# GpSimd does the scale and offset of the second layernorm's tiles, behind two VectorE operations a tile

**Profile.** How to read it: one execution, slowest core, us unless ns; L and a number is a source line. 1 busy time by engine, 2 the same in 40 slices (tenths; PEclk the granted TensorE clock), 3 DMA queues, 4 the chain that set the end, 5 groups by cost and what they waited for, 6 DMA issues and landing times.

```text
span 4920.7 us, 103719 instructions; the slowest of 8 cores (4891.5 to 4920.7 us)
## 1 busy us (share of the span) xinstructions
PE 4464.7 (91%) x37679; PEld 2079.4 (42%) x38304; DVE 2241.6 (46%) x3965; ACT 2988.8 (61%) x3716; POOL 421.0 (9%) x864
## 2 busy tenths in 40 slices
PE   6889998899899989999999999899999999888888
PEld 2334444444444444444444444444444444333333
DVE  4531134353625364463525354644435454656453
ACT  2238988776667667585768567676768575314311
POOL 1000001010101001010101010000001010101100
PEclk9999998999999999999999999999999999999999
DMA  7976553657574554634443635534443636343354
GB/s 153 157 157 147 141 160 121 171 153 182 167 191 136 175 172 137 209 129 149 135 157 129 217 122 179 177 128 152 131 154 131 221 128 192 111 150 117 127 186 164
DMA packets 288022, 764.23 MB, mean 155 GB/s; under 512 B 33584, under 2 KB 82736, under 8 KB 286512
## 3 DMA queue, kind: packets, MB, share of 16 engines
q1 hardware_dynamic: 256368, 638.92, 42.0%
q0 software_dynamic: 31168, 118.64, 10.2%
HBM read 716.55 MB, written 137.49 MB: 174 GB/s over the span
## 4 chain that ended last, share of the span: by engine, by line
PE 68%; ACT 12%; issue 8%; DVE 6%; DMA 5%; DVEq 0%; SPq 0%; POOL 0%; another core or an unknown queue 0%; ACTq 0%; POOLq 0%
PE pF L938 18%; PE pF L952 11%; PE pO L773 9%; PE pS L742 9%; ACT MP L1295 7%; PE pF L869 4%; PE pF L863 2%; PE pF L828 2%; PE pF L802 2%; PE pO L790 2%; DMA Mxr<-R 2%; ACT Mgel L1286 1%; PE pS L1522 1%; PE pS L754 1%; DMA Pxsp<-xT 1%
## 5 line engine op out<-in xcount | busy, mean ns | idle before, releaser
L1295 ACT ACTIVATE MP<-pS 128x1024 bf16<-128x1024 f32 x2048 | 1976.6, 1030 | 883.3 <-PE pS L744 866.8
L938 PE MATMUL pF<-Mhw,Mwr 128*128 128x512 bf16 x5394 | 1285.4, 384 | 52.0 <-DVE Mu L1226 9.7
L742 PE MATMUL pS<-MQ,MKT 64*128 64x512 bf16 x2048 | 687.9, 385 | 117.2 <-ACT MP L1295 89.2
L938 PEld LDWEIGHTS pF<-Mhw,Mwr 128*128 128x128 bf16 x5632 | 523.6, 99 | 629.8 <-issue 89.8
L773 PEld LDWEIGHTS pO<-MV,MP 128*128 128x128 bf16 x16384 | 571.6, 98 | 405.2 <-issue 403.1
L773 PE MATMUL pO<-MV,MP 128*128 128x65 bf16 x16384 | 726.2, 195 | 1.2 <-ACT MP L1295 1.0
L744 PE MATMUL pS<-MQ,MKT 64*128 64x512 bf16 x2048 | 693.0, 387 | 0.0
L952 PE MATMUL pF<-Mu,Mwr 128*128 128x512 bf16 x2704 | 619.7, 380 | 14.4 <-DVE Mu L1226 5.9
L1226 DVE SCALAR_TENSOR_TENSOR Mu<-pF,b1t,Mgel 128x512 bf16<-128x512 f32 x352 | 262.8, 750 | 369.5 <-PE pF L938 368.0
L742 PEld LDWEIGHTS pS<-MQ,MKT 64*128 64x128 bf16 x2048 | 146.1, 94 | 592.5 <-issue 577.6
L1220 DVE COPY Mgel<-pF 128x512 f32<-128x512 f32 x352 | 242.8, 691 | 334.0 <-PE pF L938 329.5
(11 more groups left out here) (130 smaller groups left out, 3983.8 us busy)
## 6 DMA issues: line engine op xcount, KB each, us to landing
Mwr<-wsc SPq DMA_DIRECT2D x512, 512.0 KB, 4.3
Mwr<-wsc SPq DMA_DIRECT2D x256, 352.0 KB, 4.2
MV<-vd SPq DMA_DIRECT2D x128, 520.0 KB, 6.4
MKT<-ktd SPq DMA_DIRECT2D x128, 512.0 KB, 4.7
wsc<-wall POOLq DMA_DIRECT2D x64, 512.0 KB, 7.6
zs<-Mz POOLq DMA_DIRECT2D x128, 256.0 KB, 3.4
Mxr<-zs SPq DMA_DIRECT2D x128, 256.0 KB, 5.4
Pxsp<-xT SPq DMA_DIRECT2D x8, 2048.0 KB, 16.2
```

Source lines behind the costliest of these rows:

```text
L742: pe.matmul(S[:, 0:512], K[0:64, i * 128:(i + 1) * 128], Q[0:64, hh * 512:(hh + 1) * 512], start=True, stop=True, tile_position=(0, 0))
L938: x = pe.matmul(self.f_bank(e + (0,))[:, :], slot[:, c0:c0 + 128], hw[:, c * 512:(c + 1) * 512], start=c == 0, stop=c == 7)
L1295: a.activation(P[:, :], S[:, :], AF.Exp, scale=0.125).then_inc(self.s_exp, 1)
```

**Starting point.**

| | us |
|---|---|
| median of three runs | 5076.77 |
| lowest and highest of the three | 4953.78, 5290.52 |
| the profiled execution's own time | 4922.24 |
| its span on the slowest core | 4920.7 |
| spans of the other cores | 4891.5 to 4920.7 |

**Reference program.**

```python
def layer(x, ...):                       # twice, the second block of the kernel
    h = shift_token(x); q, k, v = split(h @ wqkv, 3)
    q, k = rotary_xpos(l2norm(q) * qs, l2norm(k) * ksc)
    x = x + local_attention(q, k, v) @ wo          # windows of 512
    h = shift_token(x)                             # from here: the second layernorm
    h = (h - h.mean(-1)) / sqrt(h.var(-1) + 1e-5) * lg + lb
    a, g = split(h @ w1 + b1, 2)
    return x + (a * gelu(g)) @ w2 + b2

x = x + global_attention(layernorm(x))             # 16 heads of 64, 4096 tokens
x = x + two_layers(layernorm(x))
```

**Patch.** The first two operations of a `zn` tile stay on VectorE; the third, with its scale and offset by columns and its store as bf16, goes to GpSimd. A new semaphore tells GpSimd that a tile is ready, and `s_h2` now counts tiles and not jobs: VectorE waits for it before it writes a buffer of `tl` again, `w1g` waits for all eight, and the rotary piece, which uses the same buffers, waits for them too. Two constants of the planner change, and with them the order of the pieces.

```diff
-           'ltr': 0.5, 'wo': 1.8, 'zst': 2.3, 'zn': 2.2, 'w1g': 0.75, ...
+           'ltr': 0.5, 'wo': 1.8, 'zst': 2.3, 'zn': 1.5, 'w1g': 0.75, ...
...
         if kind == 'w1g' and e[3] == 0:
-            return d['zn', w, l, 7]
+            return d['zn', w, l, 7] + 1.4
...
         if kind == 'w1g' and j == 0:
-            pe.wait_ge(self.s_h2, PLAN.job(w, l) + 1)
+            pe.wait_ge(self.s_h2, 8 * PLAN.job(w, l) + 8)
...
         if pc == 0:
             v.wait_ge(self.s_tab, 64 * (PLAN.job(w, l) + 1))
+            if n:
+                v.wait_ge(self.s_h2, 2 * n)
             own.sync()
...
     def zn_v(self, v, own, e):
         _, w, l, c = e
-        t = self.tl[c % 2]
+        t, n = self.tl[c % 2], 8 * PLAN.job(w, l) + c
         own.sync()
+        if c >= 2:
+            v.wait_ge(self.s_h2, n - 1)
         own.sig(v.tensor_tensor(t[:, :], self.shifted(c), self.mean[:, :], op=ALU.subtract))
         if c == 0:
             v.wait_ge(self.s_A, 2 * PLAN.ln['zst', w, l] + 2)
         own.sync()
-        own.sig(v.tensor_tensor(t[:, :], t[:, :], self.A[:, :], op=ALU.mult))
-        own.sync()
-        x = v.tensor_scalar(self.hw(w, l)[:, c * 512:(c + 1) * 512], t[:, :], self.lgc[l][:, c:c + 1],
-                            self.lbc[l][:, c:c + 1], op0=ALU.mult, op1=ALU.add)
-        if c < 7:
-            own.sig(x)
-        else:
-            x.then_inc(self.s_h2, 1)
-            v.wait_ge(self.s_h2, PLAN.job(w, l) + 1)
+        v.tensor_tensor(t[:, :], t[:, :], self.A[:, :], op=ALU.mult).then_inc(self.s_t, 1)
+        if c == 7:
+            v.wait_ge(self.s_t, n + 1)
             self.halo_out(v, own, 1 + 2 * l)
...
+            elif e[0] == 'zn':
+                _, w, l, c = e
+                g.wait_ge(self.s_t, 8 * PLAN.job(w, l) + c + 1)
+                g.tensor_scalar(self.hw(w, l)[:, c * 512:(c + 1) * 512], self.tl[c % 2][:, :],
+                                self.lgc[l][:, c:c + 1], self.lbc[l][:, c:c + 1], op0=ALU.mult,
+                                op1=ALU.add).then_inc(self.s_h2, 1)
```

More of the change, by code:

```diff
@@ L152 @@
     DVE = {'wp': 1.8, 'xst': 2.3, 'xn': 2.0, 'q': 1.2, 'k': 1.2, 'v': 0.75, 'nrm': 0, 'rot': 4.6, 'rq': 0.75,
-           'ltr': 0.5, 'wo': 1.8, 'zst': 2.3, 'zn': 2.2, 'w1g': 0.75, 'w1a': 0.8, 'w2': 1.3, 'otr': 0.5, 'gelu': 0,
+           'ltr': 0.5, 'wo': 1.8, 'zst': 2.3, 'zn': 1.5, 'w1g': 0.75, 'w1a': 0.8, 'w2': 1.3, 'otr': 0.5, 'gelu': 0,
            'qp': 0.75}
@@ L640, in semaphores @@
         self.s_xs, self.s_A = sem('sq'), sem('rstd')
-        self.s_h, self.s_h2 = sem('hw'), sem('h2')
+        self.s_h, self.s_h2, self.s_t = sem('hw'), sem('h2'), sem('ln_scaled')
         self.s_sq, self.s_nr, self.s_rk = sem('qk_sq'), sem('norm_ln'), sem('rk')
@@ L1324, in gpsimd_prog @@
         zero = g.to_reg(0.0)
+        g.wait_ge(self.s_cld, 16 * 14)
         for e in PLAN.order:
```

**Predicted.** TensorE was taken to bound the kernel, busy 4464.7 of 4920.7 us. The terms summed to -10 us (-30 to +15) of about 5077 us, called no change; forecast 5060 us, between 4920 and 5130.

**After the run.** The edit hardly moved the run time (-0.37%).

| | before | after |
|---|---|---|
| median of 18 runs, us | 5156.47 | 4936.89 |
| lowest run, us | 4933.26 | 4917.14 |
| profiled execution, us | 4922.24 | 4923.21 |
| ratio after to before | | 0.9963, 95% interval 0.9950 to 0.9975 |

The ratio leaves out the executions in which the cores of one die ran at a lower granted clock, and those are why the two medians lie 4% apart. So the change saves 0.37%, which on the lowest run of before is 18 us (12 to 25): small, and clear of its interval.

The account below looks back on a forecast made before the run.

Parts of the forecast that it names:

- The mechanism: Hardly any of the 70 us taken from VectorE lies on the path; tiles queued between evictions make TensorE wait.
- the changed order: Planner's model counts the tiles 5.6 us shorter a job; some time may be gained or lost, no size given.
- the cost of the tiles: Second-layernorm tiles cost TensorE about 1.4 us a stage, 22 us over 16 stages; at most half returns, about 10 us.
- The estimate of 0.9 us: GpSimd's third operation on 512 columns, estimated from its mask's 457 ns for 256 columns.
- the two-deep buffer: Layernorm tile buffer does not stall: GpSimd's 0.9 us is shorter than VectorE's 1.4 us for the next two operations.
- The strongest way to slower: GpSimd's operation takes 4 us or more, evictions wait about 1.5 us a tile: +190 us; slower by over 2%: 0.08.

**Why the prediction was right in its mechanism and wrong in its terms.**

**The main cause.** The kernel became 0.37% faster (ratio 0.9963, 0.9950 to 0.9975; 18 us on the lowest run of before), for two reasons that add. First, VectorE also empties the two banks into which TensorE writes, in order, and its layernorm tiles are shorter by one operation of 547 ns. This counts in the last three of the fifteen stages that mix one job's tiles with the linear layers of the job before, for there no units of global attention fill TensorE's time. TensorE's waits for VectorE in the first linear layer fell there from 2.5, 2.7 and 2.7 us to 0.6, 0.8 and 0.6 us, and the stretch from the layernorm's statistics to the second linear layer shrank by 2.9, 2.2 and 2.5 us. It shrank by the same amounts when the move to GpSimd was made alone in the old order, which took the kernel to 0.9976 (0.9965 to 0.9987). Second, two constants of the planner changed the order; with these alone the kernel took 0.9985 (0.9973 to 0.9998). Five stages hand two attention units each to the next stage, and their stretch behind the statistics is shorter by 1.6 to 2.4 us. In two of the five stages that get them 1.6 and 2.2 us come back, in the other three nothing that stands out of the scatter of 1 to 1.5 us. Why the units cost less there was not isolated.

**The mechanism: right.** The prediction held that almost none of the 70 us taken from VectorE lies on the path, that what counts is the eviction queue in front of TensorE, and that the sum is small: -10 us, within -30 to +15. It called this no change. The measured -18 us (12 to 25) lies within those bounds and is a gain clear of its interval.

**The step that failed: the changed order, put at nothing.** The prediction said that some more "may come from the changed order of the work" and "may as well be lost there", with no number and no reason for nothing. With the order changed alone the kernel gained 0.15%: some 7 us (1 to 13) by the timed ratio and 3 us by the one trace of it. By the timed ratios this is most of what -10 us fell short of -18, and with it the whole is a gain clear of its interval and not the "no change" that was called. The single traces leave the split open by some microseconds: 7.0 us for the move alone, 3.0 for the order alone, 15.7 for both.

**The other term, the cost of the tiles, came close by luck.** It was "about 1.4 us a stage, 22 us over 16 stages", of which "a half at most", about 10 us, would return; the move alone gave 12 us (6 to 17) by the timed ratio and 7.6 us in the three stages of its trace. But all three factors of that term were wrong, in opposite directions:

- The size of a stage. It was read from TensorE's busy time in the last of them, 21.63 of 24 us with the tiles against 42.15 of 44 us behind them. The second figure has 192 matmul records for 197 weight loads, so it is too low; and the busy time per matmul comes out longer in the stretch with the waits, 21.63/96 = 0.225 us against 23.45/108 = 0.217 us in the same 24 us after the change. The count of weight loads would have told it: 197 in 44 us is 4.48 a us, at which the 96 loads of the tile stretch need 21.4 us; 2.6 us were lost. The measured gain of that stage is 2.5 us.
- The share that returns. Not a half but nearly all of it, 2.5 of 2.6 us. With the third operation left out of the kernel altogether that stage gains 3.0 us instead of 2.5.
- The number of stages. The last stage, which was looked at, stands for three, not for sixteen. In the twelve stages with attention units TensorE has other work between the evictions: in one of them it waited 0.2 us for VectorE in all, and the move alone changed their stretches by at most 0.1 us. In the sixteenth, that of the first job, TensorE waited only for ScalarE beside the tiles (5.2 us in 25). Together the three stages give 7.6 us.

**GpSimd: right.** The estimate of 0.9 us for its operation, from the mask's row, stands against 767 ns. VectorE was never idle ahead of a tile's first operation, so the two-deep buffer never stalled it, and leaving the operation out brought the kernel to 0.9961 (0.9943 to 0.9979), the same as the whole change within the interval. The strongest way to slower, 4 us or more an operation, did not occur: the longest was 1279 ns.

**The absolute time.** The forecast of 5060 us was built on a median of three runs, 5077 us, that spread over 337 us, 18 times the effect (and -10 us on that median is 5067, not 5060); the median after, 4936.89 us, lies in the range of 4920 to 5130, but only the ratio says something of the change.

The Trainium skill, "Perfetto Trace Analysis", section "Optimizing Scalar/DVE Operations", says that moving work from VectorE to GpSimd might not help, as the two share a read port of SBUF. Here it helped, by 0.24% with the move alone, since GpSimd was idle in those stretches and the contention cost about 0.5 us a stage.

**What to carry to other kernels.**

To price a slow stretch of TensorE, compare the count of weight loads per microsecond with that of a full stretch; the busy share hides stalls and missing records. Price each kind of stage by itself before multiplying: a stage in which other work fills the waits gives nothing back when an off-path engine gets faster, though it may charge for making it slower. When a change moves a planner's constants too, run the order and the move apart, and compare traces from a common point past the noisy start rather than by their spans.

**What the runs showed of the hardware that was not expected.**

VectorE's operations on a tile are stretched when GpSimd reads its own tile beside them. In the last stage after the change, two tiles follow the one before them after a single eviction, and their first operation takes 0.96 and 0.90 us, where the median is 0.68 (start, length):

```profile
4724.01 0.96 DVE L1202 TENSOR_TENSOR Mtl<-Mz,Mmean 128x512 f32<-128x512 f32 x1
...
4726.35 0.90 DVE L1202 TENSOR_TENSOR Mtl<-Mz,Mmean 128x512 f32<-128x512 f32 x1
```

GpSimd's operations on the tiles before them run from 4723.67 and 4725.94 us:

```profile
4723.67 0.77 POOL L1352 TENSOR_SCALAR Mhw<-Mtl,lgc,lbc 128x512 bf16<-128x512 f32 x1 [2.69 <-DVE Mtl L1206]
4725.94 0.77 POOL L1352 TENSOR_SCALAR Mhw<-Mtl,lgc,lbc 128x512 bf16<-128x512 f32 x1 [1.51 <-DVE Mtl L1206]
```

With GpSimd's operation left out the longest of VectorE's two operations are 686 and 693 ns, with it 968 and 1075. The Trainium skill, "SBUF — State Buffer", section "Who interferes with whom", says that a VectorE instruction with two inputs in SBUF contends with a GpSimd instruction that reads SBUF. Both operations have two such inputs, and the trace agrees, with at most 0.38 us added to one; the 0.28 and 0.22 us added above make the half microsecond that the last stage gains when GpSimd's operation is left out.
